# Expert blocks whose second down product takes all 128 rows of its operands instead of 48

### What does this kernel compute?

```python
INTER, E, TOPK = 176, 16, 4
scores = softmax(xt @ Wg.T)
topi = top_k(masked, TOPK)[1]            # four experts per token
h = silu(einsum('td,eid->eti', xt, W1)) * einsum('td,eid->eti', xt, W3)
expert_out = einsum('eti,edi->etd', h, W2)   # the down product, over i = 176
y = einsum('etd,te->td', expert_out, combine)
z = silu(xt @ Ws1.T) * (xt @ Ws3.T) @ Ws2.T
return y + z
```

### What does the change do?

The second chunk of the down product takes rows 0 to 127 of both operands in place of rows 0 to 47. The argument `rows` of `weights` goes.

```diff
-                def weights(i, at, width, rows=P):
+                def weights(i, at, width):
 
                     cols = expert_at(i, at, width) if i < experts else bass.ds(own[i] * EXP_W + at, width)
-                    return experts_hi[0:rows, cols], experts_lo[0:rows, cols]
+                    return experts_hi[:, cols], experts_lo[:, cols]
...
-                    for k, rows in ((0, P), (1, FE - P)):
+                    for k in range(2):
                         cols = slice(k * P, (k + 1) * P)
                         at = KD * FW + k * DM
                         if whole_products(i):
-                            mm = pe.matmul(y, hidT[0:rows, i % 2, cols], experts_w[i][0:rows, at:at + DM],
+                            mm = pe.matmul(y, hidT[:, i % 2, cols], experts_w[i][:, at:at + DM],
                                            start=(k == 0), stop=(k == 1))
                         else:
-                            mm = product3(pe, y, (hidT_hi[0:rows, i % 2, cols], hidT_lo[0:rows, i % 2, cols]),
-                                          weights(i, at, DM, rows), k == 0, k == 1)
+                            mm = product3(pe, y, (hidT_hi[:, i % 2, cols], hidT_lo[:, i % 2, cols]),
+                                          weights(i, at, DM), k == 0, k == 1)
                     mm.then_inc(y_ps, 1)
```

### What did one profiled run look like?

How to read it: one execution, slowest core, us unless ns; L and a number is a source line. 1 busy time by engine, 2 the same in 40 slices (tenths; PEclk the granted TensorE clock), 3 DMA queues, 4 the chain that set the end, 5 groups by cost and what they waited for, 6 DMA issues and landing times. The chain is left out here.

```text
span 793.3 us, 12268 instructions
## 1 busy us (share of the span) xinstructions
PE 710.9 (90%) x3946; PEld 555.7 (70%) x3946; DVE 573.5 (72%) x1075; ACT 444.7 (56%) x969; POOL 394.7 (50%) x331
## 2 busy tenths in 40 slices
PE   8698877999999996999999999999889798999950
PEld 3244333598888885899998998898768456788840
DVE  6899999754353366888888888888889867344436
ACT  2897764353434335777776776776651467455430
POOL 0599878144675454544444223223322488577720
PEclk9699999999999999999999999999999999799985
DMA  5646511110344601120210124000068122233327
GB/s 143 281 147 245 192 65 42 61 40 22 110 130 131 202 21 48 41 74 27 74 60 21 34 69 176 1 1 1 21 220 320 50 82 81 74 97 100 98 81 230
DMA packets 38823, 77.66 MB, mean 98 GB/s; under 512 B 5345, under 2 KB 20394, under 8 KB 37738
## 3 DMA queue, kind: packets, MB, share of 16 engines
q1 hardware_dynamic: 34088, 64.41, 23.6%
q0 software_dynamic: 4512, 12.33, 5.2%
q10 hardware_dynamic: 162, 0.14, 0.1%
HBM read 59.07 MB, written 17.79 MB: 97 GB/s over the span
## 5 line engine op out<-in xcount | busy, mean ns | idle before, releaser
L1184 PE MATMUL psum<-xT_hi,w_ring 128*128 128x512 f32 x272 | 91.1, 395 | 1.0 <-ACTq L285 0.7
L2501 ACT ACTIVATE a_p_exp<-psum,a_nmax 128x256 f32<-128x256 f32 x128 | 59.5, 471 | 56.6 <-DVE a_nmax L2670 56.6
L2600 POOL TENSOR_TENSOR a_rr<-a_ss,eps 128x8 f32<-128x8 f32 x32 | 6.5, 205 | 157.0 <-DVE a_ss L2651 157.0
L641 POOL TENSOR_TENSOR m_dbu<-m_du,m_b_all 128x1024 f32<-128x1024 f32 x31 | 73.7, 2399 | 11.7 <-DVE m_du L727 9.1
L735 DVE TENSOR_TENSOR_SCAN m_hst<-psum,m_dbu 128x1024 f32<-128x1024 f32 x32 | 73.1, 2284 | 0.0
L1961 POOL DMA_INDIRECT expert_rows<-y_rows,f_puts_i x47 | 55.6, 1183 | 33.3 <-ACT y_rows L1907 32.4
L1320 POOL TENSOR_TENSOR f_h_lo<-f_hid,f_h_hi 128x512 fp32r<-128x512 f32 x34 | 44.0, 1293 | 44.8 <-ACT f_h_hi L1294 44.3
L387 PE MATMUL psum<-m_hc,ident 128*128 128x512 f32 x128 | 63.6, 620 | 0.0
L2364 PE MATMUL psum<-a_kT,a_qT 128*128 128x256 f32 x256 | 60.6, 379 | 1.4 <-ACT a_kT L2493 1.4
L1956 POOL DMA_INDIRECT x_rows<-norm_rows,f_rows_i x47 | 46.0, 979 | 28.8 <-DVE f_rows_i L2114 14.8
L1184 PEld LDWEIGHTS psum<-xT_hi,w_ring 128*128 128x128 f32 x272 | 51.1, 188 | 11.9 <-issue 1.5
(11 more groups left out here) (313 smaller groups left out, 2242.3 us busy)
## 6 DMA issues: line engine op xcount, KB each, us to landing
expert<-in_experts SPq DMA_DIRECT2D x16, 608.0 KB, 8.7
m_b_all<-b_rows SPq DMA_DIRECT2D x8, 1024.0 KB, 5.8
w_raw<-in_moe SPq DMA_DIRECT2D x20, 384.0 KB, 3.1
k_raw<-m_side SPq DMA_DIRECT2D x16, 256.0 KB, 2.0
a_keys<-k_raw SPq DMA_DIRECT2D x16, 256.0 KB, 2.6
norm_rows<-xn SPq DMA_DIRECT2D x8, 512.0 KB, 7.5
added<-expert_rows SPq DMA_DIRECT2D x16, 256.0 KB, 5.8
fold_in<-in_w_fold SPq DMA_DIRECT2D x8, 384.0 KB, 3.3
```

The costliest lines, as they stand in the source:

```text
L641: pool.tensor_tensor(dbu[:, k % DBU_RING, :, :], du[:, h, :, :], b_all[:, n:n + 1, :].to_broadcast([P, G, HALF]), ALU.mult).then_inc(dbu_r ...
L1184: mm = pe.matmul(dst, a[part], b[of], start=(k == 0 and i == 0), stop=(k == KD - 1 and i == 2), skip_group_check=True)
L2501: ins = act.activation(pe_[:, n % 2, m, :], bank(hh)[:, tile * L:(tile + 1) * L], ACT.Exp, bias=nmax[:, n % 2, m:m + 1], accum_out=rsum[:, ...
```

### What were the times without the change?

| | before |
|---|---|
| median time | 792.77 us |
| the profiled execution's own time | 795.21 us |
| its span in the profile | 793.3 us |
| TensorE matmul busy over the span | 710.9 us (90%), 3946 matmuls |
| 640 to 660 us (whole-weight blocks) | TensorE 18.80 of 20 us, 76 matmuls, GpSimd 15.94, clock 1.00 |
| 680 to 700 us (split-weight blocks) | TensorE 20.00 of 20 us, 103 matmuls, GpSimd 11.77, clock 0.79 |
| 720 to 740 us (split-weight blocks) | TensorE 20.00 of 20 us, 122 matmuls, GpSimd 14.50, clock 1.00 |
| last block's scatter issued | 764.63 us |

### Did it help?

New time over old: 0.9905, so faster.

With 128 rows in the second chunk the kernel took 786.88 us (median of 16 runs, 783.69 to 791.09), against 793.71 us before in the same sessions (16 runs, 791.37 to 798.77). The ratio of the runs is 0.9905, interval 0.9885 to 0.9925: about 7.5 us less, 5.9 to 9.1. The two medians by themselves lie 6.8 us apart. The profiled execution took 784.70 us, its span is 782.8 us. The number of instructions is the same, 12268.

A forecast was written before the change was run, and what follows sets the result against it. TensorE was taken as full in the 35 split-weight blocks, with GpSimd's 2.56 us a block as the next floor. Gains of 2.7, 0.5, 1.7 and 1.2 us summed to 6.1 us: 786.8 us, between 782 and 791.

The forecast's parts named there:

- Rows are free: Second chunk's matmuls: added rows cost nothing by themselves, 281 ns with 48 rows, 295 with 128; streamed columns stay 256.
- The price of the shape inside the down product: Steps into the 48-row matmuls, 0.21 and 0.22 us against 0.12: 0.09 + 0.10 = 0.19 us a block go.
- GpSimd as the next limit: Full-clock split-weight blocks: GpSimd's 2.56 us floor cuts the gain to 0.10 us in about 27 (2.7 us).
- The blocks of whole weights: 12 blocks also waiting on weight splitting: one down product in two on the chain, 6 x 0.2, 1.2 us.
- The blocks at low clock: Some 7 blocks at clock 0.79, 3.1 us each: TensorE alone sets the pace, 0.25 us each, 1.7 us.
- a longer stretch of low clock through a fuller array: Counter-case: clock stays down another 20 us stretch, costing 3 to 4 us; about 794 us.

The follow-up runs named there:

- 48 rows alternating: Kernel before, with the split-weight down products' two chunks taken in turn, 48 rows in the second: 823.75 us against 795.19 us, ratio 1.0368.
- 128 rows plain and alternating: Plain is the changed kernel, 786.88 us; alternating takes the chunks in turn with 128 rows in both: 785.67 us against 795.19 us before, ratio 0.9874.
- 48 rows and GpSimd relieved: Kernel before, with odd blocks' gathers made plain SyncE DMAs of the first 128 stored rows: 793.41 us against 794.94 us, ratio 0.9980.
- 128 rows and GpSimd relieved: Kernel after, with odd blocks' gathers made plain SyncE DMAs: 784.00 us against 794.94 us of the kernel before, ratio 0.9862.

### Why was the prediction right, and where its terms were off?

The main cause of the gain is that TensorE no longer changes its row shape inside a block. In the kernel before, the first matmul of 48 rows started 0.21 us behind the last of 128 rows and the one after it 0.22 us later, where steps between like matmuls are 0.12 us; the weight load for it started with it and not a step ahead. The way back to 128 rows cost 0.09 us in its own step and 0.05 us in the next. So a change of shape costs 0.14 to 0.2 us at full clock. That this is the cause was shown four ways: 64 rows in the second chunk left the kernel as it was (ratio 0.9984, 0.9954 to 1.0014); 96 rows gave the whole gain (0.9891, 0.9841 to 0.9941; 128 rows 0.9905, 0.9885 to 0.9925); the same products in an order with four more changes cost 29 us (795.19 became 823.75 us, ratio 1.0368), 0.78 us a block; and that order with 128 rows throughout cost nothing (0.9874).

The Trainium skill has a rule that fits, in "TensorEngine Tiling (Array Packing)", Key Properties: "Changing tiling mode (not just tile) drains the TensorE". Its section Available Configurations has tiles of 64 rows and of 32 rows beside the full 128. The runs agree in that 48 and 64 rows cost a change and 96 do not. Whether the array is drained in the longer step or only the weight load is held back, they do not show.

Point by point:

- "Rows are free": right. One group of down-product matmuls (low weights times high rows) took 286 ns on average with 128 rows in both chunks, against 295 and 281 ns for 128 and 48 rows.
- The price of the shape inside the down product, 0.09 + 0.10 us: right. Its five steps took 0.94 and 0.88 us in two blocks of before and 0.69 us after.
- What was left out is the way back. Behind the down product stand transposes of 128 rows, so there is a second change in each block: the step to them fell from 0.21 to 0.12 us, and the step behind them from 0.19 to 0.14 us. Of the 0.33 us of both changes, 0.28 us came through, since the down product now starts 0.37 us behind the transposes of gathered rows and no longer 0.31 us; why was not tried. A block whose pace TensorE sets went from 2.65 to 2.37 us, 0.28 us less and not 0.19.
- GpSimd as the next limit, at 2.56 us a block: right. Blocks 18 to 47 took 77.89 us before (2.69 a block) and 74.54 us after (2.57 a block), 3.35 us less, where the prediction had 2.7 + 0.5 us. (A block paced by TensorE took 2.65 us before; the 2.62 us counted from its matmuls was a little low.) From 694 to 728 us GpSimd issued a gather and a scatter every 2.58 us, with no more than 0.36 us ahead of any. With every second gather taken from it the kernel of 128 rows needed 70.60 us for these blocks in place of 74.54, and the step from 48 to 128 rows was worth 8.0 us (78.60 to 70.60 us). So GpSimd takes back 3.9 to 4.6 us. The omitted way back therefore hardly showed in this term: the limit cut it off.
- The blocks of whole weights: undersized. The prediction had 1.2 us for these 12 blocks, as six down products on the chain at 0.2 us. Between the copies of blocks 1 and 12 lie 35.67 to 35.94 us in three profiles with 48 or 64 rows and 33.94 to 34.05 us in four with 96 or 128 rows, 1.8 us less on average. From the start of such a down product to the transposes behind it went 1.25 us before and 0.96 us after, and the step behind the transposes is some 0.06 us shorter, so each of the eleven blocks could have gained 0.35 us. About half came through, for TensorE stood longer ahead of the down products for VectorE's copy of the hidden rows: 2.1 us in 6 waits before, 3.9 us in 11 after. So one down product in two on the chain was right, at 0.35 us and not 0.2: the way back is missing here too. No wait of TensorE for the splitting of weights is recorded in these blocks. The three split-weight blocks behind them (12 to 15), at full clock, gave another 0.5 us (9.10 to 9.27 against 8.61 to 8.63 us).
- The blocks at low clock: oversized, and drawn from an average. The mean of 0.79 over 20 us was read as seven blocks of 3.1 us. There were three, of 4.1 to 5.0 us (the first with a wait for split weights in it), and the others ran at full clock. Where profiles with the same 3.4 us of low clock are compared, blocks 15 to 18 took 10.96 and 11.13 us with 48 or 64 rows and 10.41 and 10.35 us with 128: about 0.7 us, not 1.7.

The measured terms add up to 1.8 + 0.5 + 0.7 + 3.35 = 6.4 us, inside the measured 5.9 to 9.1 us. That the sum of 6.1 us came so near owes something to errors of opposite sign, 0.6 us too little for the whole weights and, for the blocks at low clock, 1.0 us too much. That the forecast of 786.8 us lies 0.1 us from the measured median is luck besides: it was taken from a time before of 792.77 us, which measured 793.71 us in the runs beside the result. The pair of profiles itself differs by 10.5 us, and 3.1 us of that lie in blocks 15 to 18, where the granted clock was 0.50, the lower of its two levels (1.2 GHz), for about 10 us in the profile before and for 3.4 us after.

The way in which the time would have ended on the other side, a longer stretch of low clock through a fuller array, did not come. In each profile TensorE stands for 0.9 to 2.0 us near block 15 until split weights are there (1.36 us before, 1.69 us after), and in most the clock falls behind that pause: for 10 us with 48 rows and 14 us with 48 rows alternating, for 3.4 us with 64 rows, with 128 rows plain and alternating, and with 48 rows and GpSimd relieved, and not at all with 96 rows and with 128 rows and GpSimd relieved. So one kernel's profile does not give its length, and no profile shows more of it with more rows. What sets the length was not tried.

### What carries over to other kernels?

Where a contraction is cut into chunks, look at the step from one chunk to the next: if it is longer than the steps inside a chunk, and the weight load starts with its own matmul and not with the one before, the row shape may have changed (behind a pause of TensorE a load starts so too: at 693.75 us in the profile after, the load and its matmul start together behind a pause of 0.42 us, with 128 rows throughout). A rest of 48 or 64 rows between matmuls of 128 rows was better taken over the full rows with zeros here, where both operands were already padded in memory: the rows cost nothing, and each change cost 0.14 to 0.2 us. And look at the next engine's floor before counting on the gain: here GpSimd, 0.09 us a block below TensorE, took about half of it in the long stage.

### What did the runs show that was not expected?

A change of shape costs twice: in its own step and in the next. With a change at every matmul of the down product the step was 0.31 us against 0.12.

A late gather seems to cost TensorE more than its lateness. Two blocks of the kernel after, the first held up by its gather:

```profile
692.21 0.42 DVE L2171 TENSOR_TENSOR b_hidT_lo<-psum,b_hidT_hi 128x256 fp32r<-128x256 f32 x1 [0.92 <-ACT b_hidT_hi L1901]
...
692.90 0.44 PE L1755 MATMUL psum<-ident,x_rows 128*128 128x128 f32 x2 [0.34 <-DMA x_rows<-norm_rows,f_rows_i]
...
693.75 0.38 PE L157 MATMUL psum<-experts_hi,b_hidT_hi 128*128 x1 [0.42 <-issue]
...
695.75 0.38 PE L1755 MATMUL psum<-ident,x_rows 128*128 128x128 f32 x2
...
696.12 0.38 PE L157 MATMUL psum<-experts_hi,b_hidT_hi 128*128 x1
```

The down product starts 0.85 us behind the transposes in the first and 0.37 us in the second, though its operand `b_hidT_lo` had been done since 692.63. From 650 us on the profile has ten such pauses after, 3.8 us together, and two, of 0.6 us together, before. Only two of the ten stand in blocks where TensorE is recorded as waiting for a gather; that the rest belong to the gathers too is argued from the kernel with GpSimd relieved, which has four, of 1.4 us together. Between the transposes and the down product stands the read of the block's expert number into a register (L1762); that a sequencer held at the gather's wait does this read late would fit, but it was not tried.
